# More zero products at the start, the first rows of x by two queues, and the last expert's product added straight into the output

**Profile.** How to read it: one execution, slowest core, us unless ns; L and a number is a source line. 1 busy time by engine, 2 the same in 40 slices (tenths; PEclk the granted TensorE clock), 3 DMA queues, 4 the chain that set the end, 5 groups by cost and what they waited for, 6 DMA issues and landing times.

```text
span 156.8 us, 5641 instructions; the slowest of 8 cores (153.3 to 156.8 us)
## 1 busy us (share of the span) xinstructions
PE 144.7 (92%) x2334; PEld 101.0 (64%) x2334; DVE 89.6 (57%) x236; ACT 77.9 (50%) x187; POOL 52.5 (33%) x66
## 2 busy tenths in 40 slices
PE   6919999997789899999999999999999999999990
PEld 2316766765648666557856555654658888999980
DVE  1889279397679451458891524062446947662263
ACT  0301498788632493256878312806375221468930
POOL 8995965011362330330704300170425510020020
PEclk9995799999999999999999999999999999999999
DMA  4999942331001030000000000000012234237001
GB/s 136 221 300 344 317 107 71 71 84 56 4 20 54 5 70 5 0 4 4 6 2 0 4 4 0 0 4 2 0 33 52 86 105 119 85 102 201 0 4 33
DMA packets 5369, 10.66 MB, mean 68 GB/s; under 512 B 856, under 2 KB 1760, under 8 KB 5344
## 3 DMA queue, kind: packets, MB, share of 16 engines
q1 hardware_dynamic: 5040, 9.96, 21.9%
q10 hardware_dynamic: 304, 0.34, 1.2%
HBM read 7.80 MB, written 0.13 MB: 51 GB/s over the span
## 4 chain that ended last, share of the span: by engine, by line
PE 79%; DMA 6%; issue 4%; DVE 4%; SPq 3%; ACT 3%; DVEq 0%
PE banks L1160 11%; PE banks L1132 11%; PE banks L1124 10%; PE banks L1169 6%; PE banks L1071 6%; PE banks L1092 5%; PE banks L1001 5%; PE banks L1018 5%; DMA res<-in_x 4%; PE banks L1106 3%; PE banks L1177 3%; PE banks L992 3%; PE banks L1116 2%; PE banks L1057 2%; PE banks L968 2%
## 5 line engine op out<-in xcount | busy, mean ns | idle before, releaser
L843 DVE TENSOR_TENSOR scores<-banks,decays_s 128x512 f32<-128x512 f32 x27 | 17.0, 683 | 11.4 <-PE banks L1071 11.4
L570 ACT ACTIVATE gelus<-banks,biases 128x512 f32<-128x512 f32 (+1 forms) x20 | 12.6, 645 | 18.5 <-PE banks L1124 18.4
L539 POOL TENSOR_TENSOR scores<-scores,decays_s 128x512 f32<-128x512 f32 x9 | 11.4, 1271 | 26.4 <-ACT scores L570 26.3
L1160 PE MATMUL banks<-xT,unit_s 128*128 128x256 f32 x80 | 20.0, 383 | 0.0
L1132 PE MATMUL banks<-gelus,layer_s 128*128 128x512 f32 (+1 forms) x40 | 19.3, 565 | 0.0
L520 POOL TENSOR_SCALAR var_eps<-square_sums 128x4 f32<-128x4 f32 (+1 forms) x10 | 2.0, 202 | 47.5 <-ACT banks L605 34.2
L1124 PE MATMUL banks<-rows_n,layer_s 128*128 128x512 f32 (+1 forms) x40 | 17.9, 558 | 0.0
L1160 PEld LDWEIGHTS banks<-xT,unit_s 128*128 128x128 f32 x80 | 14.7, 190 | 2.2 <-issue 0.5
L667 ACT ACTIVATE silus<-banks,small 128x256 f32<-128x256 f32 x20 | 9.2, 473 | 13.7 <-PE banks L1160 13.6
L1001 PE MATMUL banks<-rows_n,layer_s 128*128 128x512 f32 (+1 forms) x30 | 15.7, 632 | 0.0
L1071 PE MATMUL banks<-q_heads,kT 32*64 32x128 f32 x576 | 11.8, 279 | 2.5 <-issue 2.5
(11 more groups left out here) (129 smaller groups left out, 253.4 us busy)
## 6 DMA issues: line engine op xcount, KB each, us to landing
unit_s<-in_units SPq DMA_DIRECT2D x10, 384.0 KB, 3.4
layer_s<-in_layer_w SPq DMA_DIRECT2D x2, 576.0 KB, 10.6
res<-in_x SPq DMA_DIRECT2D x4, 256.0 KB, 7.1
q_heads<-qT SPq DMA_DIRECT2D x16, 64.0 KB, 2.4
v_turned<-v_tok SPq DMA_DIRECT2D x8, 128.0 KB, 2.4
layer_s<-in_layer_w SPq DMA_DIRECT2D x2, 256.0 KB, 8.3
small<-in_small SPq DMA_DIRECT2D x1, 508.0 KB, 10.5
decays_s<-in_decays SPq DMA_DIRECT2D x1, 256.0 KB, 7.4
```

The lines of the kernel that those rows point to most:

```text
L539: pool.tensor_tensor(mine, mine, over(decays_s[:, QUADS - 1], 2 * SIDES), ALU.mult).then_inc(masked.sem, 1)
L570: return act.activation(to, source, func, **more).then_inc(made.done[made.bank(step, j)], 1)
L843: taken(step, r, dve.tensor_tensor(scores[:, score_slot(step), r], p, over(decays_s[:, r], 2 * SIDES), ALU.mult))
L1160: ins = pe.matmul(to[:, n * OWN:(n + 1) * OWN], unit_s[:, u % UP_RING, a:a + P], xnT, start=True, stop=True)
```

**Timings so far.**

| | before |
|---|---|
| time, median of 3 runs | 158.03 us (157.06 to 158.35) |
| profiled execution: its own time | 158.59 us |
| its span on the slowest core | 156.8 us (all cores 153.3 to 156.8) |
| PE (TensorE matmul) busy | 144.7 us, 92% |
| VectorE, ScalarE, GpSimd busy | 89.6, 77.9, 52.5 us |
| share of the chain that ended last | PE 79%, DMA 6%, issue 4%, DVE 4% |
| moved by DMA | 10.66 MB |

**Reference program.**

```python
xn = layernorm(x)                                   # 2048 x 128
out = x + attn(xn) + moe(xn)
# attn, twice:
p = layer_norm(x) @ proj_w + proj_b                 # q, k, v, xo of 16 heads
scores = einsum(q, k) * decay
ret = (scores @ v) * silu(xo)
x = x + ret @ reto_w + reto_b
x = x + gelu(layer_norm(x) @ ffn1_w + ffn1_b) @ ffn2_w + ffn2_b
# attn ends with a layer_norm; moe:
h = silu(xf @ w1[e].T + b1[e]) * (xf @ w3[e].T + b3[e])
y = y + cw[:, e:e+1] * (h @ w2[e].T + b2[e])        # cw: weights of the two chosen experts
# the two shared experts are added with weight 1
```

**Modification.** Three more zero products are in PE's list (two before the first real product, `warm.99` behind it). The first block of x is loaded as two halves, one issued by SyncE and one by ScalarE, ahead of the small tables. The last unit's product becomes two steps, `down.9` and `last`, one for each tile of 128 tokens; each is added directly to `out_s`, which by then holds everything else, and each tile is stored by a queue of its own. All five lists and the banks are laid out anew. The start and the end of PE's list, and the code:

```diff
 PE = """
-    warm.0 warm.1 cbias/0 warm.2 warm.3 warm.4 spread.0.0/1 fold_ffn.0/2 q.0.0/3 k.0.0/4 v.0.0/5 spread.1.0/6 turn_k.0.0/0
-    x.0.0/1 q.1.0/3 v.1.0/4 spread.3.0/6 x.1.0/5 k.1.0/1 score.0.0.0/0346 q.3.0/5 spread.2.0/1 fold.1/0 kv.0.0/63 pv.0.0.0
...
-    up.8.1/2 ffn2.3.1.1 up.8.0/4 ffn2.3.1.2 down.7/3 ffn2.3.1.3 up.9.1/6 up.9.0/5 turn_r.3.4/0 down.8/3 down.9/1
+    warm.0 warm.1 warm.2 cbias/0 warm.3 warm.4 warm.5 warm.6 spread.0.0/1 warm.99 centre.0/2 k.0.0/3 q.0.0/4 v.0.0/5
+    turn_k.0.0/6 fold_ffn.0/0 spread.1.0/1 x.0.0/2 fold.1/3 q.1.0/4 k.1.0/6 spread.3.0/1 v.1.0/0 score.0.0.0/2456 q.3.0/1
...
+    ffn2.3.1.2 up.7.0/3 ffn2.3.1.3 up.8.1/5 turn_r.3.4/1 up.8.0/0 down.7/4 up.9.0/2 up.9.1/6 down.8/3 down.9/5 last/0
 """
 ACT_STEPS = """
-    spread.0.0 q.0.0 k.0.0 spread.1.0 gain_w x.0.0 q.1.0 spread.3.0 x.1.0 v.0.0 k.1.0 score.0.0.0 q.3.0 v.1.0 base.3
...
+    base.0 spread.0.0 centre.0 k.0.0 q.0.0 gain_w spread.1.0 x.0.0 q.1.0 k.1.0 spread.3.0 v.0.0 base.3 v.1.0 q.3.0
...
 DVE = """
-    stats.0 cbias stats.1 norm.0 stats.3 norm.1 stats.2 v.0.0 norm.3 turn_k.0.0 v.1.0 norm.2 v_turn.0.0 shift.3 score.0.0.0
...
-    up.7.1 down.7 ffn2.3.1.0 up.8.1 up.8.0 up.9.1 up.9.0 down.8 down.9 turn_r.3.4
+    stats.0 cbias norm.0 shift.0 stats.1 stats.3 norm.1 turn_k.0.0 norm.3 fold_ffn.0 centre_w.0 shift.3 v.0.0 stats.2 v.1.0
...
+    ffn2.3.1.0 up.7.1 up.7.0 up.8.1 up.8.0 down.7 up.9.0 up.9.1 down.8 turn_r.3.4 down.9 last
 """
...
-        out_ready = Count(sem("out_ready"), "dve", {"turn_r": 1})
+        out_summed = Count(sem("out_summed"), "dve", {"turn_r": 1})
+        out_ready = Count(sem("out_ready"), "dve", {("down", UNITS - 1): 1, "last": 1})
...
-            load_x(0)
+            sp.dma_start(res[:, 0, 0:MT // 2], x[0, :, 0:MT // 2]).then_inc(s_x[0], 16)
             load_weights(0, 0)
...
-            sp.wait_ge(out_ready.sem, out_ready.at(("turn_r", LAST, 4)))
-            sp.dma_start(out_v, out_s[:]).then_inc(s_stored, 16)
-            sp.wait_ge(s_stored, 16)
+            sp.wait_ge(out_ready.sem, out_ready.at(("down", UNITS - 1)))
+            sp.dma_start(out_v[:, 0], out_s[:, 0]).then_inc(s_stored, 16)
+            sp.wait_ge(s_stored, 16 * OWN_NT)
...
         @block.scalar
         def _(act):
+            act.dma_start(res[:, 0, MT // 2:], x[0, :, MT // 2:]).then_inc(s_x_half, 16)
             act.dma_start(small_s[0][:], small_1).then_inc(s_small[0], 16)
...
             for step in ORDER_OF["act"]:
                 step_of(step)
+            act.wait_ge(out_ready.sem, out_ready.at(("last",)))
+            act.dma_start(out_v[:, 1], out_s[:, 1]).then_inc(s_stored, 16)
...
                     for i in range(NT):
+                        if (t, i) == (0, NT // 2):
+                            dve.wait_ge(s_x_half, 16)
                         ins = dve.bn_stats(stats[:, t, i], tile_of(res[:, t], i))
...
+                elif step == ("down", UNITS - 1) or kind == "last":
+                    i = 0 if kind == "down" else 1
+                    wait_made(dve, step)
+                    dve.wait_ge(out_summed.sem, out_summed.at(("turn_r", LAST, 4)))
+                    dve.tensor_tensor(out_s[:, i], bank(step)[:, 0:P], out_s[:, i], ALU.add).then_inc(out_ready.sem, 1)
...
-                    made.wait_taken(dve, ("down", UNITS - 1))
+                    made.wait_taken(dve, ("down", UNITS - 2))
...
-                    dve.tensor_tensor(out_s[:], out_s[:], acc[:], ALU.add).then_inc(out_ready.sem, 1)
+                    dve.tensor_tensor(out_s[:], out_s[:], acc[:], ALU.add).then_inc(out_summed.sem, 1)
...
-                elif kind == "down":
-                    u = step[1]
+                elif kind in ("down", "last"):
+
+                    u = step[1] if kind == "down" else UNITS - 1
...
-                    for i in range(OWN_NT):
+                    for i in range(OWN_NT) if u < UNITS - 1 else range(1) if kind == "down" else range(1, 2):
                         for k in range(KB):
```

More of the change, by code:

```diff
@@ L74 @@
 PE = """
-    warm.0 warm.1 cbias/0 warm.2 warm.3 warm.4 spread.0.0/1 fold_ffn.0/2 q.0.0/3 k.0.0/4 v.0.0/5 spread.1.0/6 turn_k.0.0/0
-    x.0.0/1 q.1.0/3 v.1.0/4 spread.3.0/6 x.1.0/5 k.1.0/1 score.0.0.0/0346 q.3.0/5 spread.2.0/1 fold.1/0 kv.0.0/63 pv.0.0.0
-    v.3.0/5 q.2.0/4 score.0.0.1/0136 centre.3/5 turn_k.1.0/2 k.3.0/4 centre.0/6 fold_rows.1/0 up.0.1/5 pv.0.0.1
-    score.1.0.0/1436 inter.0.0 turn_k.3.0/2 score.1.0.1/5016 k.2.0/4 reto.0.0/3 pv.1.0.0 score.3.0.0/2654 pv.1.0.1
-    turn_r.0.2/0 x.3.0/1 kv.1.0/34 v.2.0/2 spread.0.2/0 centre.2/6 turn_k.2.0/1 inter.1.0 ffn1.0.0.2/5 ffn1.0.0.1/3
@@ L80 @@
[L80 to L89, removed]
@@ L90 @@
-    spread.3.3/6 down.5/1 ffn1.3.1.1/0 ffn1.3.1.2/4 down.6/2 ffn1.3.1.0/3 up.7.0/6 up.7.1/5 ffn2.3.1.0/1 ffn1.3.1.3/0
-    up.8.1/2 ffn2.3.1.1 up.8.0/4 ffn2.3.1.2 down.7/3 ffn2.3.1.3 up.9.1/6 up.9.0/5 turn_r.3.4/0 down.8/3 down.9/1
+    warm.0 warm.1 warm.2 cbias/0 warm.3 warm.4 warm.5 warm.6 spread.0.0/1 warm.99 centre.0/2 k.0.0/3 q.0.0/4 v.0.0/5
+    turn_k.0.0/6 fold_ffn.0/0 spread.1.0/1 x.0.0/2 fold.1/3 q.1.0/4 k.1.0/6 spread.3.0/1 v.1.0/0 score.0.0.0/2456 q.3.0/1
+    turn_k.1.0/0 x.1.0/2 centre.3/4 fold_rows.1/1 kv.0.0/56 fold_ffn.1/2 spread.2.0/4 up.0.0/5 q.2.0/6 pv.0.0.0 kv.1.0/42
@@ new lines @@
+    v.2.0/0 centre.2/3 centre.1/6 up.0.1/1 v.3.0/3 up.1.0/0 up.1.1/6 score.0.0.1/2431 k.3.0/5 gate/6 score.1.0.0/0125
+    turn_k.3.0/4 pv.0.0.1 inter.0.0 score.3.0.0/3560 pv.1.0.0 reto.0.0/1 score.1.0.1/2403 k.2.0/5 turn_r.0.2/6 x.3.0/1
+    turn_k.2.0/3 cw_turn/2 pv.1.0.1 inter.1.0 spread.0.2/5 kv.2.0/40 reto.1.0/6 ffn1.0.0.3/3 ffn1.0.0.0/1 kv.3.0/25
+    ffn1.0.0.2/0 ffn1.0.0.1/4 x.2.0/6 pv.3.0.0 score.3.0.1/3125 turn_r.1.2/0 ffn2.0.0.0/4 acc/6 ffn2.0.0.1 score.2.0.0/5310
+    ffn2.0.0.2 spread.1.2/2 ffn2.0.0.3 pv.3.0.1 score.2.0.1/6053 ffn1.1.0.1/1 inter.3.0 ffn1.1.0.0/2 ffn1.1.0.2/4 pv.2.0.0
@@ new lines @@
+    ffn2.1.0.0/3 reto.3.0/6 pv.2.0.1 ffn2.1.0.1 turn_r.3.2/0 inter.2.0 ffn2.1.0.2 turn_r.0.1/5 reto.2.0/1 spread.3.2/2
+    ffn1.1.0.3/4 turn_r.2.2/6 ffn1.3.0.3/0 ffn1.3.0.0/5 ffn1.3.0.2/1 ffn1.3.0.1/2 ffn2.3.0.0/4 ffn2.1.0.3 ffn2.3.0.1
+    spread.2.2/6 turn_r.1.1/0 ffn2.3.0.2 ffn1.2.0.0/5 ffn1.2.0.1/1 ffn1.2.0.2/2 ffn1.2.0.3/3 ffn2.3.0.3 ffn2.2.0.0/6
+    kvtok.1.1/0 ffn2.2.0.1 turn_r.3.1/5 ffn2.2.0.2 kvs.1.1/1 ffn2.2.0.3 kvtok.0.0/2 kvtok.0.1/3 turn_r.2.1/4 spread.3.1/0
+    kvtok.1.0/5 kvs.0.0/1 x.3.1/6 kvtok.3.0/2 kvs.0.1/3 q.3.1/0 k.3.1/4 kvs.1.0/5 kvtok.3.1/1 kvs.3.0/6 kvtok.2.1/2
@@ L92 @@
+    kvtok.2.0/3 down.0/0 up.2.1/5 score.3.1.1/4162 kvs.2.0/3 up.2.0/0 kvs.2.1/5 down.1/2 up.3.0/3 up.3.1/4 kv.3.1/16
+    down.2/0 pv.3.1.1 inter.3.1 down.3/5 up.4.1/2 reto.3.1/1 up.4.0/6 turn_r.3.3/4 up.5.1/3 up.5.0/0 down.4/5 spread.3.3/1
+    up.6.1/2 up.6.0/4 ffn1.3.1.0/6 ffn1.3.1.2/3 ffn1.3.1.1/0 ffn1.3.1.3/5 down.5/1 ffn2.3.1.0/2 down.6/4 ffn2.3.1.1 up.7.1/6
+    ffn2.3.1.2 up.7.0/3 ffn2.3.1.3 up.8.1/5 turn_r.3.4/1 up.8.0/0 down.7/4 up.9.0/2 up.9.1/6 down.8/3 down.9/5 last/0
 """
 ACT_STEPS = """
-    spread.0.0 q.0.0 k.0.0 spread.1.0 gain_w x.0.0 q.1.0 spread.3.0 x.1.0 v.0.0 k.1.0 score.0.0.0 q.3.0 v.1.0 base.3
@@ L95 @@
[L95 to L99, removed]
@@ L100 @@
-    up.5.0 turn_r.3.3 up.6.1 up.6.0 ffn1.3.1.1 ffn1.3.1.2 ffn1.3.1.0 up.7.0 up.7.1 ffn1.3.1.3 up.8.1 up.8.0 up.9.1 up.9.0
-    turn_r.3.4
+    base.0 spread.0.0 centre.0 k.0.0 q.0.0 gain_w spread.1.0 x.0.0 q.1.0 k.1.0 spread.3.0 v.0.0 base.3 v.1.0 q.3.0
+    score.0.0.0 x.1.0 centre.3 spread.2.0 base.2 q.2.0 base.1 up.0.0 centre.2 centre.1 up.0.1 up.1.1 up.1.0 score.0.0.1
+    k.3.0 score.1.0.0 v.3.0 gate score.3.0.0 score.1.0.1 k.2.0 turn_r.0.2 x.3.0 v.2.0 cw_turn ffn1.0.0.3 ffn1.0.0.0
+    ffn1.0.0.2 ffn1.0.0.1 x.2.0 score.3.0.1 turn_r.1.2 score.2.0.0 score.2.0.1 ffn1.1.0.1 ffn1.1.0.0 ffn1.1.0.2 turn_r.3.2
@@ L102 @@
+    turn_r.0.1 ffn1.1.0.3 turn_r.2.2 ffn1.3.0.3 ffn1.3.0.0 ffn1.3.0.2 ffn1.3.0.1 turn_r.1.1 ffn1.2.0.0 ffn1.2.0.1 ffn1.2.0.2
+    ffn1.2.0.3 turn_r.3.1 turn_r.2.1 x.3.1 q.3.1 k.3.1 v.3.1 up.2.1 score.3.1.1 up.2.0 up.3.0 up.3.1 up.4.1 up.4.0
+    turn_r.3.3 up.5.1 up.5.0 up.6.1 up.6.0 ffn1.3.1.0 ffn1.3.1.2 ffn1.3.1.3 ffn1.3.1.1 up.7.1 up.7.0 up.8.1 turn_r.3.4
+    up.8.0 up.9.0 up.9.1
 """
 DVE = """
-    stats.0 cbias stats.1 norm.0 stats.3 norm.1 stats.2 v.0.0 norm.3 turn_k.0.0 v.1.0 norm.2 v_turn.0.0 shift.3 score.0.0.0
@@ L105 @@
[L105 to L109, removed]
@@ L110 @@
-    kvtok.3.0 kvs.1.0 down.0 up.2.1 kvtok.2.0 score.3.1.1 kvtok.2.1 up.2.0 down.1 kvs.3.0 up.3.0 kvs.2.0 kvs.2.1 up.3.1
-    down.2 kv.3.1 down.3 gated.3.1 up.4.1 reto.3.1 up.4.0 up.5.1 up.5.0 down.4 up.6.1 spread.3.3 up.6.0 down.5 down.6 up.7.0
-    up.7.1 down.7 ffn2.3.1.0 up.8.1 up.8.0 up.9.1 up.9.0 down.8 down.9 turn_r.3.4
+    stats.0 cbias norm.0 shift.0 stats.1 stats.3 norm.1 turn_k.0.0 norm.3 fold_ffn.0 centre_w.0 shift.3 v.0.0 stats.2 v.1.0
+    score.0.0.0 norm.2 kv.0.0 v_turn.1.0 shift.2 v_turn.0.0 fold_ffn.1 turn_k.1.0 shift.1 fold.1 fold_rows.1 centre_w.1
@@ new lines @@
```

(22 more changed lines are left out.)

**Effect.** The edit cost 16.0% of the run time.

The kernel became slower: 183.29 us median (181.94 to 183.49, 4 runs) against 158.19 us (157.06 to 159.28), a ratio of 1.160 with a 95% interval of 1.146 to 1.174. The forecast was 154.0 us.

A forecast was written before the change was run, and what follows sets the result against it. The prediction took TensorE to bound the kernel, with gains only at its two ends: 2.5 (clock) + 1.0 (x) - 0.7 (ScalarE) + 1.2 (tail) = 4.0 us out of 158.03, so 154.0 us, range 152.3 to 156.8.

The forecast's parts named there:

- I allow nothing for the new order in the middle: Middle of the kernel: the new order was given 0 us, since TensorE is full on either side.
- The first rows of x took 6.90 us to land: Head: x loaded in two halves should land about 1 us sooner than the 6.90 us read from the profile.
- The clock holds: 2.5 us won: Head: three more zero products, each 0.94 us, keep TensorE's clock from falling to 0.50; 2.5 us won.
- base ahead of the spread gives back 0.5 to 1 us: Head: four ScalarE `base` operations (some 1.7 us) before the first spread, and `gain_w` waiting for weights, lose 0.5 to 1 us.
- The tail: 1.2 us: Tail: one half-size add of some 0.25 us replaces three VectorE operations after the last product; 1.2 us won.
- The rival named, 159.8 us: Earlier q and v transfers queue behind weights, first scores wait, new engine waits eat the rest: 159.8 us; no separate chance.
- The chance of 0.05 given to any slowdown: Whole kernel: 0.05 for slower by over 1%, beside 0.83 for faster by over 1% and 0.12 for within 1%.

**Why the prediction was wrong.**

The forecast was 154.0 us, 4.0 us less than before: 2.5 us for a TensorE clock kept high at the head, 1.0 for an earlier x, 1.2 at the tail, less 0.7 for four operations put ahead on ScalarE. In what follows, "uncut" stands for executions in which no core's clock went to 0.8125 of full speed.

**The main cause of the 183.29 us is a cut of TensorE's clock to 0.8125.** It came on at least one die in all five executions of the first measurement. In the profiled one it came at about 18 us and stayed for some 150 us, and the cut die took 178.4 us where the other took 156.7. The same kernel, run again at another time with no core cut in six executions, took 162.95 us. Of the 25 us lost, about 20 are the cut (183.29 - 162.95, on two occasions on which the times of the kernel before lay 0.2 us apart) and about 5 the new order. The prediction had no term and no rival for a clock below 1.0 in TensorE's full stretch; it read the trace before, in which the clock was 1.00 there on every core, as what the chip gives.

**What brings the cut is only partly settled.** The kernel before was never cut beside the first measurement, where the changed one was cut in 5 of 5 executions. On one chip the kernel before was cut on two cores in 3 of 7 executions. There two kernels that differ from the changed one by x's load or by one moved step were cut in 8 of 8, on six or all eight cores; the new order without zero products, with two places altered, was cut in 2 of 4. On a chip where the kernel before was cut in 1 of 17, the changed kernel was cut in 0 of 6. So something outside the kernel, the chip or the moment, decides whether the cut comes, and where it does come the changed kernel and its close relatives meet it more. Not the idle time at 17.9 us (cut in 4 of 4 without it) and not x's split load (cut in 4 of 4 without it) is the cause. The zero products alone were cut in only 2 of 22 executions, but these ran on two chips on one of which the changed kernel was not cut either and on the other of which it was not run. So whether they bring the cut, alone or together with the new order, stays open for an occasion that is prone to it; nor was a start out of step tried.

The Trainium skill, "TensorE: Matmul & The Clock Gate", section "Seeing it yourself", describes a peak-current limit that takes a whole die to 13/16 of the clock within about 5 to 20 us of a third core starting dense matmuls, and holds it while the load lasts. The level (0.8125) and the holding agree with the trace of the changed kernel. The time does too: the third core of the cut die began its first product of normalised rows at 11.16 us, and the cut came at 18.06 us, 6.9 us later. Two things here differ, and the measurement decides: the kernel before ran all eight cores at 1.00 for more than 120 us in its profiled execution, and cuts on two cores of a die alone came several times (cores 2 and 3 at 0.856, cores 0 and 1 at 0.989 and 0.978 in the same execution).

**"I allow nothing for the new order in the middle": wrong, and the cause of the smaller loss.** In uncut executions on one chip, the new order with its loads and tail cost 165.4 against 158.3 us, and with the zero products on either side 162.95 against 157.1 us. The x loads in halves and the split last product, alone on the old order, gave a ratio of 1.003, so the order is what costs. Its worst place was in sight in GpSimd's list: `var.1`, the second block's reciprocal deviation, was moved behind `x_bias`, which waits for a table until about 16 us. TensorE then waits for it from 17.9 us on, to between 18.9 and 21.4 us in the two profiled executions of the changed kernel, and behind that the clock falls to 0.5 on four cores in the one and on seven in the other. With that one step put ahead of `x_bias` again, on a chip where both kernels were cut, the time went from 182.55 to 178.20 us. Another new wait for other engines, of 0.7 to 0.9 us, comes at 44 to 51 us on every core ahead of a score product; in the kernel before no such wait between 28 and 60 us is longer than 0.2 us. What this and the rest of the new order cost was not tested one by one.

**"The first rows of x took 6.90 us to land": a row read wrongly.** That transfer was the second block's. VectorE's old order had the second block's statistics ahead of the first block's normalisation, so the chain went through it. The first block was there at 4.29 us before and at 3.78 us after on the same core: 0.5 us won, not 1.0. And it was hidden, since the next step is GpSimd's, which fills buffers until 7.9 us before and 7.7 us after. With x in one load again, all eight cores of the changed kernel still began their first q/k product at 13.84 us.

**"The clock holds: 2.5 us won": the clock held, most of the time did not come.** The zero products kept the clock at 1.00 from 12 to 16 us, and q and k of the first block took 1.96 us instead of 3.76 on the slowest core. Alone on the old order, they won 0.6% on one chip (0.994, interval 0.991 to 0.997) and nothing measurable on another; inside the new order 165.4 - 162.95 = 2.4 us. On the old order the 2.5 us run into the next wait. In the two profiled executions of the zero products alone, thirteen cores kept the clock at the head, and on eleven of them TensorE then waited at 22 to 27 us: 0.4 to 1.4 us for the transfer of `q_heads`, or 1.2 to 1.3 us for VectorE's scores, or both. The three cores on which the clock fell all the same waited for neither. Two cores of one execution, the first with the clock kept and the second with it at 0.5 from 11.6 to 15.0 us, at the first score product:

```profile
23.08 1.20 PE L1071 MATMUL banks<-q_heads,kT 32*64 32x128 f32 x64 [0.89 <-DMA q_heads<-qT]
23.83 1.21 PE L1071 MATMUL banks<-q_heads,kT 32*64 32x128 f32 x64
```

The first began its q/k product 1.7 us sooner (13.70 against 15.41 us), was 0.75 us ahead here, and ended at 152.1 against 152.5 us. The slowest cores of that execution were two that met a low clock later, at 28.6 and 28.8 us, behind the wait for the scores: 154.9 and 155.3 us.

**"base ahead of the spread gives back 0.5 to 1 us": too small.** The four operations take 1.65 us, as forecast, but ScalarE needs 2.9 us in all (from 10.09 to 13.03 us), since a table load of 1.28 us comes ahead of them. In the kernel before that load ran at 4.52 us, while nothing waited for ScalarE. So the first q/k product started at 13.84 us on seven of eight cores, against 13.06 to 14.24 before: it runs faster, but it begins no sooner. With `base` moved back, together with another product and without the zero products, it began at 11.68 to 13.78 us.

**"The tail: 1.2 us": right, within the new order.** On all eight cores the distance from TensorE's end to the span's end went from 3.9 to 4.0 us down to 2.8 to 3.0 us. On the old order the same edit won only 0.4 us of it.

**The rival named, 159.8 us, was near the uncut 162.95 us by one of its two parts.** New waits between engines did come. The other part, first scores that wait for q's and v's transfers behind the weights, did not: on no core of the two profiled executions of the changed kernel does TensorE wait for `q_heads` there. The chance of 0.05 given to any slowdown was far too low for a change that lays out five lists anew.

**What to carry to other kernels.**

Judge a new order by its lists: look at each step that was moved behind one that waits for a late transfer, on the small engines above all. Here a stop of GpSimd for 4.5 us became a stop of TensorE for 1.0 to 3.5 us, and on most cores a low clock behind it. Look up which transfer a row of the chain is, by the order of issue, before a sum is built on it, and ask of each gain at the head which wait comes next. The same kernel on all eight cores was cut in 5 of 5 executions on one occasion and in 0 of 6 on another, with ratios of 1.160 and 1.029. So measure such a change on more than one occasion and chip, and read each core's clock before the time.

**What the runs showed of the hardware.**

A cut to 0.8125 can hit two cores of a die (0 and 1, or 2 and 3) and leave the other two, and its frequency differs between three chips, each used at one time, for one and the same kernel: 0 of 19, 1 of 17 and 3 of 7 executions of the kernel before. It is worth some 15 to 21 us in a kernel of 157 us.

Two short VectorE operations of 128x4 elements took 2.6 us in the changed kernel, from VectorE's timeline on core 7:

```profile
3.78 0.87 DVE L748 BATCH_NORM_STATS2 stats<-res 128x6 f32<-128x128 f32 x4 [2.40 <-DMA res<-in_x]
4.68 0.38 DVE L751 BATCH_NORM_AGGREGATE mean_var<-stats 128x2 f32<-128x6 f32 x4
5.10 2.65 DVE L754 TENSOR_SCALAR var_eps<-mean_var 128x4 f32<-128x4 f32 x1
5.18 2.58 DVE L755 TENSOR_SCALAR var_eps<-mean_var 128x4 f32<-128x4 f32 x1
```

They end at 7.75 and 7.76 us, with GpSimd's fill of `v_heads`, from GpSimd's timeline on the same core:

```profile
4.21 3.51 POOL L495 MEMSET v_heads<- 128x4096 f32 x1
7.83 2.00 POOL L514 TENSOR_TENSOR rstd<-var_eps,minus_half 128x4 f32<-128x4 f32 x2
```

The kernel before has the same at its head: there the operation took 2.35 us and ended at 7.96 us, with the fill of `v_heads` (7.94 us). The second block's same operation took 0.20 us in the kernel before, at 9.88 us. The Trainium skill, "SBUF — State Buffer", section "Who interferes with whom", states that a `tensor_scalar` in a two-port mode and a GpSimd instruction block one another for the whole instruction, whichever was issued first going first. The trace agrees in the end times, and in that the statistics before it, which are no such operation, ran at 0.22 us each beside the fills. It does not agree for every GpSimd instruction: the operation at 9.88 us began inside GpSimd's `rstd` instruction of 9.04 to 10.05 us and was not held, so what is shown is the block by the fills. No run moved the fill, so how much the head would gain stays open.
